# Causal running sums of the tokens: from matrix products in the preparation to VectorE scans inside the attention stage, on eight cores

## Chip, cores and metric

The kernel runs on the eight cores of one Trainium2 chip, one launch for all. The metric is the device time in microseconds (us) of the slowest core. The cores don't exchange data. Two cores share one sequence of the batch: one takes the even tiles of 128 tokens as queries, the other the odd ones, and both hold all keys.

## What is computed

The input x has shape (4, 2048, 256). It is normalised to xn (layer norm without weights), and the output is

```python
x + shaped_attention(xn) + class_attention(xn)
```

shaped_attention (16 heads of 16 channels) uses the tokens themselves as values and mixes three matrices:

```python
shaped = beta * att + alpha * Id - gamma * MC   # att: causal softmax
y = einsum('bhqk,bhkd->bhqd', shaped, v)        # v: xn by heads
```

Id is the identity. MC is the softmax of 10000 * tril, so row t holds 1/(t+1) in its first t+1 columns: its product with v is **the running sum of the tokens up to t, divided by t+1**. The change concerns that term. class_attention is a second attention without a causal mask; tokens fall in two classes by the similarity of their queries to a guide vector (over all four sequences), and attend only within their class. A projection with W_proj and a bias follow it.

## The kernel before

All constants have short names: P = 128 (a tile of tokens, and the partitions), C = 256 channels in KC = 2 chunks, QB = 512 (a block of tokens), TILES = 16 tiles of keys, OWN = 8 tiles of queries. The core's own query tiles are the even ones of its order of tiles: on the second core of a pair the tiles are swapped in pairs by the host.

**prepare** (L214) loads and normalises. TensorE projects eight blocks of tokens for the similarity (L342, jobs `q`), then turns the normalised tokens `xn` into `xn_t`, channels by tokens (L358, jobs `turn`, copied out of PSUM by ScalarE at L399). Its last jobs are `mean` (L361 to L373): for each of the eight query tiles p, the running sum in PSUM, 256 columns wide, in three matrix products: `upto` (a triangle of ones) times tile 2p, `before` (all ones or all zeros, by the core) times tile 2p+1, and `ones` times `acc[p]`, the sum of all tiles before. `acc` is made by GpSimd (L421 to L426). VectorE then adds each result times `share` (-gamma over the count of tokens) to `base`, the output under construction (L502). Before that, VectorE computes the similarity terms of the first eight blocks (`similarity_terms`, L189 to L193: a reciprocal of the root, a refinement, a product). ScalarE ends prepare with 16 copies of `xn` into `v_a` (L403), the causal values' table, where 17 elements per head hold 16 channels and a one. The block of prepare ends when every engine is done; only then does attend begin.

**attend** (L1069) has one list of events, and each engine walks through it in order, doing its part of each. `attend_plan` (L789) makes the list: `main` is in a fixed order, `stream` holds the items of the maxima, and a search merges the two by the costs in `Pace` and `EVENT_COST` (L711). The kinds that matter here:

- A `job` is a product of a block of 512 tokens with 128 columns of a weight, in two halves (`begin` and `job`), 0.88 us each. `JOBS` (L577) starts with six splits, that is keys and queries of the causal half (L635), then the remaining tokens' similarity (`x`, L618) and the class half's values (`v`, L612), then the other splits. A job writes one of three banks (four later), so it waits for the job three before it to be read.
- A split is parted into three bf16 pieces: ScalarE writes the high one (L649), VectorE the rest (L656), ScalarE the middle one (L685), GpSimd the low one (L690), and SyncE stores them (L698) and loads them back in another layout (L519). From the seventh split on, ScalarE copies the bank into `spl["whole"]` and GpSimd takes VectorE's part (L676).
- `dots` and `norms` (L172, L184) and then `terms` on VectorE are the second half of the similarity, in the buffers `root` and `root_t`.
- An `item` is two matrix products of queries by keys into two of three PSUM slots (L1285, with a mask at L1295), and VectorE takes the row maximum of each (L1582). Slots go round; TensorE waits for a slot until it is read. `turn_max`, `turn_o` and others use the same slots.
- `exp` and `pv` are the attention itself: logits (L1353), exponentials on ScalarE (L1498), and their product with the values (L1387).

## Time and profile before

| what | us |
|---|---|
| median of 3 runs | 771.83 |
| fastest and slowest of them | 751.49, 857.61 |
| the profiled execution | 749.93 |
| its span, slowest core (core 7) | 747.8 |
| TensorE busy (96% of the span) | 715.9 |
| VectorE busy (81%) | 607.0 |
| ScalarE busy (64%) | 476.8 |
| GpSimd busy (12%) | 86.8 |

The span goes from the first to the last instruction; the time also holds what lies around it, here 2.1 us. PE is TensorE, DVE VectorE, ACT ScalarE, POOL GpSimd. TensorE's busy time is modelled from pipelined matmuls. An fp32 product stands as two records in the trace, a transpose as one. In a timeline row, the bracket tells how long the engine was idle before and what released it.

### The profile page before, as it was taken

How to read it: one execution, taken by the hardware profiler on the slowest of the kernel's cores; microseconds unless marked ns; L12 is line 12 of the kernel's file. 1: busy time of each engine (PE TensorE's matmuls, PEld its weight loads, DVE VectorE, ACT ScalarE, POOL GpSimd, SP SyncE). 2: the span in 40 equal slices, each digit the busy share in tenths (PEclk: the TensorE clock that was granted, in tenths of full speed). 3: DMA queues.
4: the chain of work that ended last, by engine and by line, in shares of the span. 5: the costliest groups of instructions: out<-in, count | busy, mean ns of one | idle time of the engine just before them, and what ended most of it. 6: DMA issues, size and time to landing. Idle time of an engine off the chain costs nothing.

```text
span 747.8 us, 15475 instructions; the slowest of 8 cores (742.8 to 747.8 us)
## 1 busy us (share of the span) xinstructions
PE 715.9 (96%) x6400; PEld 248.4 (33%) x6400; DVE 607.0 (81%) x1136; ACT 476.8 (64%) x609; POOL 86.8 (12%) x85
## 2 busy tenths in 40 slices
PE   6999999899899999999999999999999999999997
PEld 3365433344324334333332232222322232222333
DVE  3863078788989999999999999999999999999022
ACT  2363323454787677676767767767777767778873
POOL 4252105586000000000000000000000000000000
PEclk9999999999999999999999999999999999999999
DMA  8865876445702404206007000320000000000001
GB/s 200 273 213 107 174 127 113 107 118 148 145 2 43 87 1 90 47 2 135 2 1 134 2 2 1 71 64 1 2 2 2 1 1 3 2 1 1 3 22 35
DMA packets 26653, 46.47 MB, mean 62 GB/s; under 512 B 6008, under 2 KB 16768, under 8 KB 26456
## 3 DMA queue, kind: packets, MB, share of 16 engines
q1 hardware_dynamic: 26072, 43.92, 25.6%
q0 software_dynamic: 512, 1.57, 1.4%
q8 instruction: 50, 0.82, 0.5%
q14 instruction: 19, 0.16, 0.1%
HBM read 32.48 MB, written 10.51 MB: 57 GB/s over the span
## 4 chain that ended last, share of the span: by engine, by line
PE 76%; DVE 11%; ACT 3%; issue 1%; ACTq 0%; DVEq 0%
PE att_o_ps L1387 23%; PE att_score L1353 20%; PE att_slot L1285 15%; DVE att_part_max L1582 8%; PE att_score L618 4%; PE att_score L635 4%; ACT prob L1498 3%; PE att_score L612 2%; PE att_slot L1446 1%; PE att_slot L1436 1%; PE att_score L1338 1%; PE att_o_ps L1381 1%; PE att_slot L1295 1%; PE att_o_ps L172 0%; PE att_score L184 0%
## 5 line engine op out<-in xcount | busy, mean ns | idle before, releaser
L1582 DVE TENSOR_REDUCE att_part_max<-att_slot 128x1 f32<-128x512 f32 (+1 forms) x832 | 504.3, 662 | 50.7 <-PE att_slot L1295 25.6
L1498 ACT ACTIVATE prob<-att_score 128x1024 f32<-128x1024 f32 (+1 forms) x452 | 395.5, 929 | 145.4 <-PE att_score L1353 118.3
L1353 PE MATMUL att_score<-ops_qt,ops_kt 60*128 60x512 bf16 (+7 forms) x1792 | 221.5, 355 | 2.9 <-ACT prob L1498 1.0
L1285 PE MATMUL att_slot<-ops_kt,ops_qt 58*128 58x512 bf16 (+1 forms) x832 | 158.3, 377 | 14.9 <-DVE att_part_max L1582 14.0
L1387 PE MATMUL att_o_ps<-prob,v_f 128*17 128x512 f32 x1024 | 135.0, 598 | 0.0
L1285 PEld LDWEIGHTS att_slot<-ops_kt,ops_qt 58*128 58x128 bf16 x832 | 39.9, 93 | 223.8 <-DVE att_part_max L1582 215.7
L1353 PEld LDWEIGHTS att_score<-ops_qt,ops_kt 60*128 60x128 bf16 (+1 forms) x1792 | 76.4, 95 | 91.3 <-ACT prob L1498 37.8
L1387 PE MATMUL att_o_ps<-prob,v_a 128*17 128x512 f32 (+3 forms) x768 | 80.6, 491 | 0.0
L342 PE MATMUL cls_bank<-ops_kt,w_p 128*128 128x512 f32 x64 | 30.3, 628 | 2.5 <-DMA ops_kt<-in_x_t 1.6
L618 PE MATMUL att_score<-ops_kt,w_p 128*128 128x512 f32 x64 | 31.4, 616 | 0.0
L690 POOL TENSOR_TENSOR prob<-prob 128x512 bf16<-128x512 f32 x24 | 28.2, 1176 | 22.3 <-ACT prob L685 22.3
L1387 PEld LDWEIGHTS att_o_ps<-prob,v_f 128*17 128x17 f32 x1024 | 17.3, 95 | 36.2 <-issue 34.2
L1550 POOL TENSOR_TENSOR base<-base,att_y_sb 128x256 f32<-128x256 f32 x8 | 5.8, 730 | 188.4 <-DVE att_y_sb L1699 188.4
L1476 ACT ACTIVATE ops_qt<-att_score 128x512 f32<-128x512 f32 x16 | 9.6, 597 | 24.1 <-PE att_score L618 24.0
L635 PE MATMUL att_score<-prob,w_f 128*128 128x512 f32 x48 | 24.5, 623 | 0.0
L676 POOL TENSOR_TENSOR prob<-spl_whole,prob 128x512 f32<-128x512 f32 x18 | 22.2, 1232 | 16.6 <-ACT prob L667 15.8
L635 PE MATMUL att_score<-prob,w_a 128*128 128x512 f32 x48 | 21.9, 602 | 1.2 <-PEq L228 1.2
L665 ACT COPY spl_whole<-att_score 128x512 f32<-128x512 f32 x18 | 10.5, 586 | 17.2 <-PE att_score L635 16.7
L1698 DVE RECIPROCAL att_inv<-att_slot 128x16 f32<-128x16 f32 (+1 forms) x20 | 4.7, 233 | 18.4 <-PE att_slot L1446 16.4
L685 ACT CAST prob<-prob 128x512 bf16<-128x512 f32 x24 | 15.0, 625 | 6.7 <-DVE prob L656 5.0
L342 PEld LDWEIGHTS cls_bank<-ops_kt,w_p 128*128 128x128 f32 x64 | 12.5, 200 | 20.2 <-issue 15.9
L1387 PEld LDWEIGHTS att_o_ps<-prob,v_a 128*17 128x17 f32 x768 | 12.8, 95 | 18.4 <-issue 14.2
(161 smaller groups left out, 434.1 us busy)
## 6 DMA issues: line engine op xcount, KB each, us to landing
ops_kt<-in_x_t SPq DMA_DIRECT2D x16, 512.0 KB, 12.1
k_parts<-prob SPq DMA_DIRECT2D x32, 192.0 KB, 2.8
ops_kt<-k_parts SPq DMA_DIRECT2D x16, 384.0 KB, 7.7
ops_kt<-k_parts SPq DMA_DIRECT2D x16, 256.0 KB
q_parts<-prob SPq DMA_DIRECT2D x16, 192.0 KB, 2.8
ops_qt<-q_parts SPq DMA_DIRECT2D x16, 192.0 KB, 8.5
prob<-in_x_own SPq DMA_DIRECT2D x1, 2048.0 KB, 17.2
ops_kt<-k_parts SPq DMA_DIRECT2D x16, 128.0 KB
```

The costliest lines, as they stand in the source:

```text
L342: mm = nc.tensor.matmul(out[:, :], w_c[:, k, m * P:(m + 1) * P], xb[blk][:, k, :], start=(k == 0), stop=(k == KC - 1))
L612: mm = nc.tensor.matmul(out[:, t * C:(t + 1) * C], xn_t[:, k, at:at + P], const["w_f"][:, k, 2 * C:3 * C], start=(k == 0), stop=(k == KC - 1))
L618: mm = nc.tensor.matmul(out, similar["w_c"][:, k, m * P:(m + 1) * P], similar["xb"][blk][:, k, :], start=(k == 0), stop=(k == KC - 1))
L635: mm = nc.tensor.matmul(out, w[:, k, at:at + P], tokens, start=(k == 0), stop=(k == KC - 1))
L676: nc.gpsimd.tensor_tensor(spl["rest"][:, s % REST_RING, :], spl["whole"][:, x % WHOLE_RING, :], split_place(spl, s, 0), ALU.subtract).then ...
L685: nc.scalar.copy(split_place(spl, s, 1), spl["rest"][:, s % REST_RING, :]).then_inc(spl["mid_made"], 1)
L690: nc.gpsimd.tensor_tensor(split_place(spl, s, 2), spl["rest"][:, s % REST_RING, :], split_place(spl, s, 1), ALU.subtract).then_inc(spl["lo ...
L1285: mm = nc.tensor.matmul(slots[:, (k + par) % SLOTS, 0:w], qt[n % BUFS][rows, 2 * a, q0:q0 + P], kt[n % BUFS][rows, 2 * a, kb * QB:kb * QB ...
L1353: mm = nc.tensor.matmul(pair[:, par, lo:QB], kt[n % BUFS][rows, 2 * a + part, j * P:(j + 1) * P], qt[n % BUFS][rows, 2 * a + part, i * QB ...
L1387: mm = nc.tensor.matmul(o_ps[32 * h:32 * h + VW, lo:QB], v[:, j, h0 + h, :], prob[:, s % PRING, h, lo:QB], start=(j == 0), stop=(s in last ...
L1498: nc.scalar.activation(prob[:, s % PRING, heads, lo:QB], score[:, banks, lo:QB], ACT.Exp, scale=SCALE).then_inc(exp_done, 1)
L1582: nc.vector.tensor_reduce(maxima[:, par, a, t, kb:kb + 1], slots[:, (k + par) % SLOTS, 0:w], AX.X, ALU.max).then_inc(slot_used, 1)
```

## The change

The running sums leave prepare. VectorE computes them inside attend from the transposed tokens `xn_t`, where tokens lie along the free axis: four reductions give the sum of each tile (`sums`, beside the first four jobs), a few small operations the sum in front of each query tile (`befores`, beside the fifth), and 16 scans, one for each query tile and chunk of channels, the running sums (`running`, beside eight following jobs). Four events `mean_turn` transpose them back on TensorE into one of the three slots of the maxima, and VectorE adds them to `base` from there. The running sums lie in `spl["whole"]`, `root` and `root_t`, which are free then. In prepare the jobs `mean`, GpSimd's sums `acc` and the additions to `base` go; GpSimd makes the 16 copies of the values' table in ScalarE's place. The planner gets costs for the new events.

```diff
@@ prepare @@
-    jobs += [("mean", pp) for pp in range(OWN // 2)]
...
-            pe.wait_ge(acc_made, OWN - 1)
-            for pp in range(OWN // 2):
-                out = begin(("mean", pp))
-                for half in range(2):
-                    p = 2 * pp + half
-                    dst = out[:, half * C:(half + 1) * C]
-                    nc.tensor.matmul(dst, shape_const(const, "upto"), xn[:, 2 * p, :], start=True, stop=False)
-                    mm = nc.tensor.matmul(dst, shape_const(const, "before"), xn[:, 2 * p + 1, :],
-                                          start=False, stop=(p == 0))
-                    if p:
-                        mm = nc.tensor.matmul(dst, const["ones"][:, :], acc[:, p, :], start=False, stop=True)
-                mm.then_inc(made, 1)
...
-            act.wait_ge(values_set, 2)
-            for t in range(TILES):
-                nc.scalar.copy(v_a[:, t, :, 0:D], xn[:, t, :].rearrange("p (h d) -> p h d", d=D))
...
-            chain = Chain(pool, acc_made)
-            for p in range(1, OWN):
...
-                    chain.link(nc.gpsimd.tensor_tensor(acc[:, p, :], acc[:, p - 1, :], acc[:, 0, :], ALU.add))
+            pool.wait_ge(values_set, 1)
+            for t in range(TILES):
+                nc.gpsimd.tensor_copy(v_a[:, t, :, 0:D], xn[:, t, :].rearrange("p (h d) -> p h d", d=D))
...
-            for pp in range(OWN // 2):
-                n = number[("mean", pp)]
-                dve.wait_ge(made, n + 1)
-                for half in range(2):
-                    p = 2 * pp + half
-                    ins_ = nc.vector.scalar_tensor_tensor(base[:, p, :], bank[n % BANKS][:, half * C:(half + 1) * C],
-                                                          share[:, p:p + 1], base[:, p, :], ALU.mult, ALU.add)
-                ins_.then_inc(free[n % BANKS], 1)
@@ attend_plan @@
-EVENT_COST = {"edges": 2.4, "ends": 1.7, "classes": 1.9, "key_classes": 2.1, "query_classes": 1.4}
+EVENT_COST = {"sums": 1.15, "befores": 1.0, "running": 0.75, "edges": 2.4, "ends": 1.7, "classes": 1.9, "key_classes": 2.1, "query_classes": 1.4}
...
+    beside = {JOBS[x]: [("sums", x)] for x in range(4)}
+    beside[JOBS[4]] = [("befores",)]
+    for x in range(OWN):
+        beside[JOBS[FIRST + x]] = [("running", x)]
+    for x in range(OWN // 2):
+        beside.setdefault(JOBS[FIRST + 2 * x + 2], []).append(("mean_turn", x))
...
-        main += after.get(JOBS[job], [])
+        main += beside.get(JOBS[job], []) + after.get(JOBS[job], [])
...
+        elif kind == "mean_turn":
+            pace.take_slots(kind, event[1:], FULL, 0.22, 0.75, pace.vector + 0.1)
@@ attend @@
+        running = ([spl["whole"][:, x // 2, x % 2 * C:x % 2 * C + C] for x in range(4)]
+                   + [buf[:, x * C:(x + 1) * C] for buf in (root, root_t) for x in range(2)])
...
+                elif kind == "mean_turn":
+                    k, pp = event[1:]
+                    pe.wait_ge(running_made, 2 * pp + 2)
+                    for half in range(2):
+                        for c in range(KC):
+                            at = half * C + c * P
+                            mm = nc.tensor.transpose(slots[:, k % SLOTS, at:at + P],
+                                                     running[2 * pp + half][:, c * P:(c + 1) * P], ident)
+                    mm.then_inc(slot_made, 1)
...
+                elif kind == "sums":
+                    k, part = divmod(event[1], 2)
+                    tokens = xn_t[:, k, part * T // 2:(part + 1) * T // 2].rearrange("p (a t) -> p a t", t=P)
+                    nc.vector.tensor_reduce(tile_sums[:, k, part * OWN:(part + 1) * OWN], tokens, AX.X, ALU.add)\
+                      .then_inc(sums_made, 1)
+                elif kind == "befores":
+
+                    dve.wait_ge(sums_made, 2 * KC)
+                    pairs = tile_sums[:, :, :].rearrange("p c (a two) -> p c a two", two=2)
+                    for c in range(KC):
+                        nc.vector.memset(sums_before[:, c, 0:1], 0.0).then_inc(sums_made, 1)
+                        nc.vector.tensor_tensor_scan(sums_before[:, c, 1:OWN + 1], pairs[:, c, :, 0], pairs[:, c, :, 1],
+                                                     0.0, ALU.add, ALU.add).then_inc(sums_made, 1)
+                    dve.wait_ge(sums_made, 4 * KC)
+                    chain.link(nc.vector.scalar_tensor_tensor(begins[:, :, :], pairs[:, :, :, 1],
+                                                              shape_const(const, "before")[:, 0:1],
+                                                              sums_before[:, :, 0:OWN], ALU.mult, ALU.add))
+                elif kind == "running":
+                    p = event[1]
+                    for c in range(KC):
+                        ins_ = nc.vector.tensor_tensor_scan(running[p][:, c * P:(c + 1) * P],
+                                                            xn_t[:, c, 2 * p * P:(2 * p + 1) * P],
+                                                            sums_before[:, 0, 0:1].broadcast_to([P, P]),
+                                                            begins[:, c, p:p + 1], ALU.add, ALU.add)
+                    ins_.then_inc(running_made, 1)
+                elif kind == "mean_turn":
+                    pp = event[2]
+                    for half in range(2):
+                        p = 2 * pp + half
+                        ins_ = nc.vector.scalar_tensor_tensor(base[:, p, :], slots[:, k % SLOTS, half * C:(half + 1) * C],
+                                                              share[:, p:p + 1], base[:, p, :], ALU.mult, ALU.add)
+                    ins_.then_inc(slot_used, 1)
```

On TensorE, where prepare ends and attend begins, this stood before. `cls_bank` is a PSUM bank of prepare, `att_score` one of the job banks, `ops_kt` the buffers in which the other tokens lie, and the branches mark the end of prepare:

```order
L358 MATMUL cls_bank<-shapes,prob 128x128 x32
L368 MATMUL cls_bank<-prob,shapes 128x256
L369 MATMUL cls_bank<-prob,shapes 128x256
L368 MATMUL cls_bank<-prob,shapes 128x256
L369 MATMUL cls_bank<-prob,shapes 128x256
L372 MATMUL cls_bank<-ops_qt,ones 128x256
```

The last three of these lines then come six times more before the branches, 23 products in all, and attend goes on with 12 halves of L635, 16 of L618, the dots (L172), the values (L612), the norms (L184) and three halves of L618 before the first item. Now:

```order
L354 MATMUL cls_bank<-shapes,prob 128x128 x32
L227 UNCONDITIONAL_BRANCH
L1245 UNCONDITIONAL_BRANCH
L600 MATMUL att_score<-prob,w_a 128x512 x12
L583 MATMUL att_score<-ops_kt,w_p 128x512 x6
L1407 MATMUL att_slot<-shapes,spl_whole 128x128 x4
L583 MATMUL att_score<-ops_kt,w_p 128x512 x4
L1407 MATMUL att_slot<-shapes,spl_whole 128x128 x4
L583 MATMUL att_score<-ops_kt,w_p 128x512 x4
L1407 MATMUL att_slot<-shapes,att_y_sb 128x128 x4
L583 MATMUL att_score<-ops_kt,w_p 128x512 x2
L172 MATMUL att_o_ps<-ops_kt,sim_w_dot 32x512 x8
```

The products are gone, and three of the four turns stand behind the ninth, the eleventh and the thirteenth job; the fourth comes behind the values' job. The first item comes after one half of L583 behind the norms.

On VectorE the same place, before (L193 is the last step of the similarity terms):

```order
L193 TENSOR_TENSOR sim_term<-cls_root,cls_dots 128x512
L502 SCALAR_TENSOR_TENSOR base<-cls_bank,cls_share,base 128x256 x8
L228 UNCONDITIONAL_BRANCH
L1553 UNCONDITIONAL_BRANCH
L1557 CAST att_o_sb<-shapes 128x1024
L656 TENSOR_TENSOR prob<-att_score,prob 128x512 x6
L1582 TENSOR_REDUCE att_part_max<-att_slot 128x1 x24
```

And now, from the fourth of the six rests of splits on (three pairs like the first two lines stand ahead of it):

```order
L621 TENSOR_TENSOR prob<-att_score,prob 128x512
L1605 TENSOR_REDUCE att_tile_sums<-prob 128x8
L621 TENSOR_TENSOR prob<-att_score,prob 128x512
L1612 MEMSET att_sums_before 128x1
L1613 SCALAR_TENSOR_TENSOR att_sums_before<-att_tile_sums 128x8
L1612 MEMSET att_sums_before 128x1
L1613 SCALAR_TENSOR_TENSOR att_sums_before<-att_tile_sums 128x8
L1616 SCALAR_TENSOR_TENSOR att_begins<-att_tile_sums,shapes,att_sums_before 128x16
L621 TENSOR_TENSOR prob<-att_score,prob 128x512
L1622 SCALAR_TENSOR_TENSOR spl_whole<-prob,att_begins,att_sums_before 128x128 x6
L1631 SCALAR_TENSOR_TENSOR base<-att_slot,share,base 128x256 x2
```

L1622 are the scans: six stand between the last rest and the first addition from a slot, ten more in pairs and fours between the later ones. Behind the last norms, the row of half jobs that TensorE has before it is given an item again is one shorter. Before:

```order
L184 MATMUL att_score<-ops_qt,shapes 32x512 x8
L1285 MATMUL att_slot<-ops_kt,ops_qt 128x512 x2
L635 MATMUL att_score<-prob,w_a 128x512 x9
L1285 MATMUL att_slot<-ops_kt,ops_qt 128x512 x2
L635 MATMUL att_score<-prob,w_a 128x512
```

Now:

```order
L184 MATMUL att_score<-ops_qt,shapes 32x512 x8
L1265 MATMUL att_slot<-ops_kt,ops_qt 128x256 x2
L1275 MATMUL att_slot<-ident_halves,mask_exp 128x64 x4
L600 MATMUL att_score<-prob,w_a 128x512 x8
L1265 MATMUL att_slot<-ops_kt,ops_qt 128x512 x2
L600 MATMUL att_score<-prob,w_a 128x512
```

Three more items stand ahead of these norms than before; further on the two orders differ in places in the same way.

## Rows read from the trace of the kernel before

**Rows 1.** The page's head and its row of busy times.

```profile
span 747.8 us, 15475 instructions; the slowest of 8 cores (742.8 to 747.8 us)
...
PE 715.9 (96%) x6400; PEld 248.4 (33%) x6400; DVE 607.0 (81%) x1136; ACT 476.8 (64%) x609; POOL 86.8 (12%) x85
```

**Rows 2.** Stages: busy us of engines (x instructions), granted clock, DMA share, GB/s.

```profile
61.95:94.80 32.85, 32.85 (x102) 13.69 (x102) 4.84 (x7) 12.69 (x22) 8.09 (x8) 1.00 0.80 170
94.80:187.00 92.20, 87.18 (x383) 34.91 (x384) 76.80 (x135) 37.46 (x69) 47.89 (x46) 0.98 0.54 121
187.00:700.00 513.00, 500.04 (x5327) 157.19 (x5324) 479.89 (x881) 375.11 (x443) 6.88 (x9) 1.00 0.16 31
700.00:747.80 47.80, 42.74 (x402) 15.04 (x390) 9.05 (x24) 29.16 (x32) 0.00 (x0) 1.00 0.07 23
```

**Rows 3.** Waits of TensorE, 94.8 to 187 us: us in total, times, longest.

```profile
PE att_slot L1285 <- DVE att_part_max L1582: 5.0, 9, 0.9
```

**Rows 4.** TensorE's timeline, 47 to 73 us: start, us, line, operation [idle <-releaser].

```profile
47.07 3.71 PE L358 MATMUL cls_bank<-shapes,prob 128*128 128x128 f32 x32
50.62 0.60 PE L368 MATMUL cls_bank<-prob,shapes 128*128 128x256 f32 x2
...
60.12 0.59 PE L372 MATMUL cls_bank<-ops_qt,ones 128*128 128x256 f32 x2
61.95 10.54 PE L635 MATMUL att_score<-prob,w_a 128*128 128x512 f32 x24 [1.24 <-PEq L228]
```

**Rows 5.** Timeline of VectorE, 36 to 62 us.

```profile
36.47 2.92 DVE L482 SCALAR_TENSOR_TENSOR base<-prob,alpha,base 128x2048 f32<-128x2048 f32 x1
...
47.91 3.35 DVE L191 RECIPROCAL cls_root<-cls_root 128x512 f32<-128x512 f32 x1 [6.17 <-ACT cls_root L394]
...
53.20 0.69 DVE L159 TENSOR_TENSOR cls_root<-cls_root,cls_root_t 128x512 f32<-128x512 f32 x1
53.93 0.69 DVE L193 TENSOR_TENSOR sim_term<-cls_root,cls_dots 128x512 f32<-128x512 f32 x1
...
60.75 0.88 DVE L502 SCALAR_TENSOR_TENSOR base<-cls_bank,cls_share,base 128x256 f32<-128x256 f32 x2 [1.71 <-PE cls_bank L372]
```

**Rows 6.** Timeline of ScalarE, 51 to 57 us.

```profile
51.59 5.04 ACT L403 COPY v_a<-prob 128x256 f32<-128x256 f32 x16
```

**Rows 7.** GpSimd: timeline from 36 us, then a group by form (busy, mean ns).

```profile
36.52 0.72 POOL L421 TENSOR_TENSOR ops_qt<-prob 128x256 f32<-128x256 f32 x1 [7.06 <-DVE prob L477]
37.32 2.65 POOL L423 TENSOR_TENSOR ops_qt<-prob 128x256 f32<-128x256 f32 x1
...
L1535 POOL CAST ops_qr<-shapes 128x256 bf16<-128x256 f32 x2 | 0.7, 388 | 0.0
```

**Rows 8.** Timeline, 72 to 96 us, of ScalarE, VectorE and GpSimd.

```profile
72.62 0.59 ACT L649 CAST prob<-att_score 128x512 bf16<-128x512 f32 x1 [0.81 <-DMA k_parts<-prob]
...
75.18 0.69 DVE L656 TENSOR_TENSOR prob<-att_score,prob 128x512 f32<-128x512 f32 x1 [1.25 <-ACT prob L649]
95.25 0.76 DVE L1582 TENSOR_REDUCE att_part_max<-att_slot 128x1 f32<-128x256 f32 x2 [19.38 <-PE att_slot L1295]
...
76.68 1.16 POOL L690 TENSOR_TENSOR prob<-prob 128x512 bf16<-128x512 f32 x1 [0.79 <-ACT prob L685]
```

**Rows 9.** VectorE's groups by form: busy us, mean ns.

```profile
L1582 DVE TENSOR_REDUCE att_part_max<-att_slot 128x1 f32<-128x256 f32 x64 | 24.1, 418 | 21.6 <-PE att_slot L1295 21.0
...
L1568 DVE TENSOR_TENSOR att_packed<-att_minus_max,att_high_max 128x16 f32<-128x16 f32 x16 | 2.7, 168 | 0.0
...
L1619 DVE TENSOR_REDUCE att_ends<-y_f 16x2 f32<-16x1024 f32 x1 | 1.2, 1207 | 0.0
```

**Rows 10.** Timeline of VectorE and GpSimd, 128 to 131 us.

```profile
128.51 1.52 DVE L159 TENSOR_TENSOR att_y_sb<-att_y_sb,att_y_t 128x512 f32<-128x512 f32 x1
...
128.15 1.33 POOL L690 TENSOR_TENSOR prob<-prob 128x512 bf16<-128x512 f32 x1
```

**Rows 11.** Waits of TensorE over the whole span.

```profile
PE att_slot L1285 <- DVE att_part_max L1582: 14.0, 40, 0.9
```

25 lines of the change are left out of this document (11 added, 14 removed).

## The prediction

> **What bounds the kernel now.** The page's head comes first: the eight cores span 742.8 to 747.8 us [rows 1], so they are balanced and the page's core, the slowest, speaks for all. Its engine row says TensorE [rows 1]: busy 715.9 of 747.8 us, VectorE 607.0. An average does not say where a change pays, so I cut the span into stages [rows 2]. After 62 us TensorE is idle for only 0.0 + 5.0 + 13.0 + 5.1 = 23 of 686 us; whoever takes work from TensorE, or an idle gap in front of it, gets it back at the end almost one to one. In its list of waits from 94.8 to 187 us [rows 3] the only partner is VectorE: the maxima of the logits (L1582) must leave a slot before the next item may be written. So there VectorE is the second bound; from 61.95 to 94.8 us it is the reverse, TensorE never idle and VectorE busy 4.84 of 32.85 us [rows 2]. That idle VectorE is what the change spends.
>
> The place touched is the end of `prepare`. The last transposes of the tokens end about 50.7 us; then TensorE runs the 23 matrix products of the running sums, and the first product of `attend` starts at 61.95 [rows 4].
>
> **Removed from the end of prepare.** 23 products of 256 columns stand as 46 records, from 50.62 to 60.71 us: 0.2155 us apiece, 9.9 us, at full clock [rows 4]. VectorE adds each of the four results to `base` behind them; the last pair ends at 61.63 and TensorE goes on 0.32 us later [rows 4, 5]. What is late next, with these gone? The block ends when every engine has. TensorE would be done at 50.8, ScalarE has made xn_t when it begins the values' table at 51.6 [rows 6], but VectorE's chain on the similarity root runs from 47.91 to 54.62 us [rows 5] and nothing in the change shortens it. So `attend` begins at 54.62 + 0.32 = 54.94 instead of 61.95: **-7.0 us**. Of the 11.2 us that the stage lost to the running sums only this comes back, since TensorE will stand idle for about 4.1 us behind the reciprocal.
>
> **The values' table on GpSimd.** ScalarE's 16 copies ran from 51.59 to 56.63 us, 0.315 apiece [rows 6]; left there, they would end 2 us behind VectorE. On GpSimd they take the place of the 13 additions and can start at 36.5, when the tokens are normalised [rows 7]. The trace shows no such copy there. From below: a CAST of 256 elements took 0.39 us [rows 7]; from above: an addition of 256 elements took 0.72, and 2.65 where it stood behind VectorE's 2.92 us operation on `base` [rows 5, 7]. I take 0.5: 16 x 0.5 = 8.0, plus 2 us for that one stall, end at 46.5. They are free up to (54.6 - 36.5) / 16 = 1.13 us apiece. **0.0 us**.
>
> **The turns on TensorE.** Each of four `mean_turn` events transposes four squares of 128 x 128 in fp32, in the slots' ring, between the projections of the other tokens. The 32 transposes of L358 took 3.71 us, 0.116 apiece [rows 4]; 16 of them are **+1.9 us**, all on the path, as TensorE has no gap there. Slots are free: the first item comes only behind them.
>
> **The sums and scans on VectorE.** In this stage it has one thing to do: the rests of six splits (0.69 us each), with 1.25 us of idle time before most of them [rows 8]. In each of the first four gaps now stands a reduction of 1024 elements; L1619 took 1.21 us for as many [rows 9]. It fits by 0.04 us. That matters because the chain is tight: a rest frees the bank that TensorE's third job from there writes. The fifth split has 0.8 us of slack in addition, as ScalarE waits there for a store to land [rows 8]. Behind the fifth rest come five small operations, 0.17 to 0.2 us each by rows of their size [rows 9], about 1.0 us, again in a gap of 1.25. For both I write **+0.1 us**, between 0 and 0.6.
>
> The 16 scans of 128 elements are not in the trace. Bounds: below, 0.17 us, what a VectorE operation of 16 elements costs; above, the reciprocal's rate, 3.35 us per 512 elements or 0.84 us [rows 5, 9]. I take 0.42 us, what a maximum over 256 elements takes [rows 9], so an element at half that rate. The first turn waits for four scans. By before's clock they can begin at 75.87, behind the last rest [rows 8], and the turn stands behind nine jobs of 10.54 / 6 = 1.76 us after 61.95 [rows 4], at 77.8. 4 x 0.42 = 1.7, ready at 77.6: no wait. But GpSimd's last L690, 1.16 us, begins at 76.68, in the middle of them [rows 8], and both engines read SBUF. What that does is in the trace: the same tensor_tensor of two SBUF tiles took 0.69 us with GpSimd idle (53.20) and 1.52 us at 128.51, beside GpSimd's additions [rows 5, 10]. A scan can so be held by up to 1.2 us: ready at 78.8, a wait of 1.0. By the extreme prices the wait is 0 or (75.9 + 3.4 + 1.2 - 77.8) 2.7 us. I take **+0.5 us**. The later turns are two jobs and a turn, 4.0 us, apart on TensorE, while four scans and two additions to `base` need 4 x 0.42 + 0.88 = 2.6 us: hidden. Over all VectorE gains 4 x 1.21 + 1.0 + 16 x 0.42 = 12.6 us of work, with the additions to `base` 16, and has 28 idle in the window, so nothing of it should reach the first item.
>
> On this meeting of engines the Trainium skill has a rule (SBUF — State Buffer, "Who interferes with whom"): a VectorE instruction with two SBUF inputs contends with a GpSimd instruction that reads SBUF, and whichever issues first holds the shared pair for its whole length. By that rule the four reductions (one input) are never held and the scans are; the rows at 53.20 and 128.51 agree with it. Without it the wait would be 0, with it up to 1.0 us. The same skill says of the scan (DVE: opcode table, instruction layouts, handler registers and perf-mode slots, "6. Datapath and trigger behaviour") that it runs at half throughput, which no row here shows; at that rate the estimate would be 0.3 to 0.4 us for 128 elements, and the wait unchanged.
>
> **What follows behind.** Orders from there on come out a little differently. The first item of maxima now stands two half jobs (1.76 us) earlier: it moves by -7.0 + 1.9 + 0.6 - 1.8 = -6.3 us, its first maximum from 95.25 [rows 8] to about 88.9. Its operands move with the splits, by -7.0, so the transfers keep their distance. As VectorE is the second bound until 187, its larger lead takes a part of TensorE's 5.0 us of idle time there [rows 2, 3]; at most 1.7, I take **-0.5 us**. Behind the last norms VectorE runs a second chain of reciprocal and refinement, at least the 6.7 us of the first [rows 5], while no slot comes free; TensorE is covered there by nine half jobs before and eight now, so a loss of up to 0.9 is within my range. From 187 us the work is the same, and the order differs in places only.
>
> **Sum.** -7.0 + 0.0 + 1.9 + 0.1 + 0.5 - 0.5 = -5.0 us. The profiled execution took 749.93 us (span 747.8). 749.9 - 5.0 = **745 us**, 0.7% less. The median of the three runs shown is 771.83, but the fastest took 751.49, like the profiled one; my number is for such executions. About 2% (15 us) is what a measurement of this kernel tells from no change.
>
> **Rivals.**
> 1. *The wait moves from prepare into attend.* Scans at the reciprocal's 0.84 us and held by GpSimd: first turn 2.7 us late, then 4 x 0.84 + 0.88 = 4.2 against 4.0 us per turn, 0.8 more in all; the rests late by 0.6. -7.0 + 1.9 + 4.1 = -1.0: **749 us**. For it: a gap of 1.25 for an operation of 1.21. Against it: rings of three banks.
> 2. *VectorE was the bound of the items.* Then the lead of the first item counts, not TensorE's sum, and the gain is 6.3 to 7: **743 us**. For it: all of TensorE's waits from 94.8 to 187 are for VectorE [rows 3]. Against it: they are 5.0 of 92 us.
> 3. *The new order costs.* 40 waits of TensorE for the maxima sum to 14.0 us over the span [rows 11]. A plan made for other costs with half as much again eats 5 to 7 us: **751 us**. For it: items stand in other places throughout. Against it: their number and size are the same.
> 4. *GpSimd becomes the end of prepare (slower).* The copies write 16 pieces of 16 elements with a gap behind each. At the stalled price of 2.65 us apiece they end at 36.5 + 42.4 = 78.9, and `attend` begins 17.3 us later than before; with the turns and waits 749.9 + 17.3 + 1.9 + 0.1 = **769 us**. It decides from (61.6 - 2.5 - 36.5) / 16 = 1.4 us apiece on. Against it: additions, which read twice as much, take 0.72 when nobody disturbs them [rows 7].
>
> **How the numbers follow.** Forecast (742.5 to 747.5 us) 0.52; rival 1 0.18; rival 2 0.14; rival 3 0.10; rival 4 0.06. The range runs from 741 (rival 2 with no wait at the scans) to 752 (rivals 1 and 3) and leaves rival 4 and the ends out. Faster by over 2% would need 15 us, more than the whole stage of the running sums holds: 0.02. Slower by over 2% is most of rival 4: 0.04. Within 2%: 0.94.
>
> **What would show it.** Right: `attend`'s first product near 54.9 us, with the similarity term on VectorE ending 0.3 us before; GpSimd's 16 copies ended by 48; the first maximum near 88.9; four groups of transposes of 0.46 us; scans of 0.3 to 0.5 us, one near the first turn held longer. Wrong: a first product behind 55.5 (another engine ended prepare), a TensorE wait over 1.5 us at a turn, rests of splits more than 1.94 us apart, or waits for maxima well above 14 us in all. The forecast fails as a whole if TensorE's idle time after 187 us changes by more than 3 us.

## The result, and the profile after

Over all executions the changed kernel takes 754.61 us at the median, the kernel before 751.61. The ratio is **1.0037, 95% interval 1.0021 to 1.0054**: about 2.8 us slower, where 5 us faster was forecast. Executions in which a die ran at a lower clock are left out of every ratio here. The profiled execution took 754.88 us. Its page's head and busy times:

```profile
span 753.1 us, 15428 instructions; the slowest of 8 cores (742.4 to 753.1 us)
...
PE 714.6 (95%) x6370; PEld 244.6 (32%) x6370; DVE 618.1 (82%) x1161; ACT 472.3 (63%) x593; POOL 82.5 (11%) x88
```

VectorE has 11 us more work [rows 1]. TensorE is busy for only 1.3 us less, although the edit takes 9.9 us of products away and adds 1.9 us of transposes; the rest of that gain went into work at a lower clock, as the next rows show. One core takes 742.4 us and another 753.1; before they lay between 742.8 and 747.8. The list of cores (span and mean granted clock) shows what goes with it. Before, seven cores had a clock of 1.000 and one 0.998.

```profile
core 1: 742.4 us, clock 0.998
...
core 5: 753.1 us, clock 0.989
...
core 7: 751.9 us, clock 0.991
```

**The end of prepare, as forecast.** TensorE's timeline of the changed kernel (core 5) has the place of [rows 4]:

```profile
48.01 3.71 PE L354 MATMUL cls_bank<-shapes,prob 128*128 128x128 f32 x32
55.86 13.41 PE L600 MATMUL att_score<-prob,w_a 128*128 128x512 f32 x24 [4.14 <-PEq L227]
69.10 5.31 PE L583 MATMUL att_score<-ops_kt,w_p 128*128 128x512 f32 x12
74.25 0.60 PE L1407 MATMUL att_slot<-shapes,spl_whole 128*128 128x128 f32 x4
```

`attend` starts at 55.86 us. The forecast had 54.94; in this run the chain on the root also began 0.93 us later than in [rows 5], at 48.84. From the start of that chain to the first product it is 7.02 us, before 14.04: the term of -7.0 is exact. (The first product stands behind 55.5 us, where the prediction wanted to see another engine at the end of prepare; it is VectorE's chain all the same, only begun later.) VectorE's timeline shows what ends the stage and what the new work costs:

```profile
48.84 3.35 DVE L191 RECIPROCAL cls_root<-cls_root 128x512 f32<-128x512 f32 x1 [8.70 <-ACT cls_root L377]
...
54.87 0.69 DVE L193 TENSOR_TENSOR sim_term<-cls_root,cls_dots 128x512 f32<-128x512 f32 x1
...
63.05 0.69 DVE L621 TENSOR_TENSOR prob<-att_score,prob 128x512 f32<-128x512 f32 x1 [0.97 <-ACT prob L614]
63.66 1.21 DVE L1605 TENSOR_REDUCE att_tile_sums<-prob 128x8 f32<-128x1024 f32 x1
65.00 0.69 DVE L621 TENSOR_TENSOR prob<-att_score,prob 128x512 f32<-128x512 f32 x1
...
71.50 3.21 DVE L1622 TENSOR_TENSOR_SCAN spl_whole<-prob,att_begins,att_sums_before 128x128 f32<-128x128 f32 x6
74.89 0.87 DVE L1631 SCALAR_TENSOR_TENSOR base<-att_slot,share,base 128x256 f32<-128x256 f32 x2 [0.18 <-PE att_slot L1407]
```

The reductions take 1.21 us and the rests follow each other by 1.94 to 1.95 us, on the edge that the prediction drew. Six scans take 3.21 us, one of them beside GpSimd's operation, and the later ones 0.42 us apiece (pairs of 0.83 to 0.85). GpSimd's timeline, for the copies that [rows 6] had on ScalarE:

```profile
36.02 7.82 POOL L399 COPY v_a<-prob 128x256 f32<-128x256 f32 x16 [7.03 <-DVE prob L450]
```

That is 0.49 us apiece where 0.5 was taken, ended at 43.8 us. Up to here every estimate held, except that nobody priced the number in TensorE's bracket, 4.14 us of idle time.

**What was not forecast: the clock.** Windows of the same core (each engine's busy us and instructions, then the granted clock):

```profile
54.00:58.00 4.00, 2.14 (x3) 1.14 (x4) 2.18 (x4) 0.00 (x0) 0.00 (x0) 0.60 0.12 43
58.00:60.00 2.00, 2.00 (x3) 0.71 (x3) 0.00 (x0) 0.35 (x1) 0.00 (x0) 0.50 1.02 106
60.00:62.00 2.00, 2.00 (x4) 0.87 (x3) 1.73 (x2) 0.85 (x2) 0.23 (x1) 0.59 0.89 152
62.00:66.00 4.00, 4.00 (x10) 1.71 (x9) 2.91 (x5) 1.89 (x4) 2.09 (x2) 1.00 0.77 162
```

Behind the 4.1 us of idle time TensorE is granted half its clock (1.2 instead of 2.4 GHz), on all eight cores: for about 6.8 us on cores 0 and 5, for about 3.4 us on the other six. Behind the 1.24 us of before it was not. The first 24 records of splits take 13.41 us here instead of 10.54 [rows 4], and 12.23 us on core 1, one of the six. The first maximum comes at 91.75 us instead of the 88.9 that was forecast. From the start of the root's chain it is 4.4 us earlier than before; in the run with full clock here (e1 below, core 5) it is 6.5, against 6.3 forecast.

**What was not forecast: the items.** TensorE's waits between 60 and 200 us (total, times, longest), then over the whole span:

```profile
PE att_slot L1265 <- DVE att_part_max L1571: 7.2, 12, 1.4
```

```profile
PE att_slot L1265 <- DVE att_part_max L1571: 14.8, 40, 1.4
```

The same rows of before are 5.7, 11, 0.9 and [rows 11] 14.0, 40, 0.9. In the stretch just behind the second similarity chain the clock falls a second time, here on five cores (0, 3, 4, 5, 7), before on one. Core 5:

```profile
136.00:138.00 2.00, 2.00 (x6) 0.40 (x4) 1.57 (x3) 0.00 (x0) 1.03 (x1) 0.68 0.66 174
138.00:140.00 2.00, 2.00 (x4) 0.50 (x2) 1.29 (x2) 0.00 (x0) 0.00 (x0) 0.50 0.74 196
```

**What was not forecast: a stop near the end.** TensorE's timeline of core 5 at 697 us:

```profile
697.64 1.35 PE L1333 MATMUL att_score<-ops_qt,ops_kt 60*128 60x512 bf16 x8
698.95 1.01 PE L1361 MATMUL att_o_ps<-prob,v_f 128*17 128x8 f32 x105
702.57 0.33 PE L1361 MATMUL att_o_ps<-prob,v_f 128*17 128x8 f32 x23 [2.62 <-issue]
702.83 0.67 PE L1435 MATMUL att_slot<-shapes,att_o_sb 128*128 128x128 f32 x4
703.43 1.89 PE L1333 MATMUL att_score<-ops_qt,ops_kt 60*128 60x512 bf16 x8
```

In the middle of a run of 128 records (64 fp32 products of 8 columns), which wait for nothing, TensorE stands still for 2.6 us, and the next eight logits take 1.89 us instead of 1.05 (half clock again). Cores 2, 5 and 7 have this, the other five have not; before none had.

Three suspects, then: the clock behind the gap, the order, and the stop. All experiments are small edits of the changed kernel or of the one before, timed in five rounds against the kernel before on the same chip; e1 to e4 shared one chip, e5 to e8 a second, e9 and e10 a third, e11 and e12 a fourth.

### The profile page after: what moved, and what is told of

The parts are those of the page before. It is cut to its first block, busy times and chain, and to the rows that moved or that the text cites. A ratio compares the mean times of both kernels' runs of the same rounds, so it can differ in the third digit from the quotient of the medians.

```text
span 753.1 us, 15428 instructions; the slowest of 8 cores (742.4 to 753.1 us)
## 1 busy us (share of the span) xinstructions
PE 714.6 (95%) x6370; PEld 244.6 (32%) x6370; DVE 618.1 (82%) x1161; ACT 472.3 (63%) x593; POOL 82.5 (11%) x88
## 4 chain that ended last, share of the span: by engine, by line
PE 76%; DVE 11%; ACT 4%; issue 2%; ACTq 0%
PE att_o_ps L1367 23%; PE att_score L1333 20%; PE att_slot L1265 15%; DVE att_part_max L1571 8%; PE att_score L600 4%; PE att_score L583 4%; ACT prob L1487 4%; PE att_score L577 2%; PE att_slot L1435 1%; PE att_slot L1425 1%; PE att_score L1318 1%; PE att_o_ps L1361 1%; PE att_slot L1275 1%; PE att_o_ps L172 0%; PE att_score L184 0%
## 5 line engine op out<-in xcount | busy, mean ns | idle before, releaser
L1265 PE MATMUL att_slot<-ops_kt,ops_qt 58*128 58x512 bf16 (+1 forms) x832 | 158.3, 377 | 15.8 <-DVE att_part_max L1571 14.8
L583 PE MATMUL att_score<-ops_kt,w_p 128*128 128x512 f32 x64 | 32.1, 617 | 0.0
L600 PE MATMUL att_score<-prob,w_a 128*128 128x512 f32 x48 | 26.4, 699 | 4.1 <-PEq L227 4.1
```

Of the source, the lines that this page charges most:

```text
L583: mm = nc.tensor.matmul(out, similar["w_c"][:, k, m * P:(m + 1) * P], similar["xb"][blk][:, k, :], start=(k == 0), stop=(k == KC - 1))
L600: mm = nc.tensor.matmul(out, w[:, k, at:at + P], tokens, start=(k == 0), stop=(k == KC - 1))
L1265: mm = nc.tensor.matmul(slots[:, (k + par) % SLOTS, 0:w], qt[n % BUFS][rows, 2 * a, q0:q0 + P], kt[n % BUFS][rows, 2 * a, kb * QB:kb * QB ...
```

## The experiments

**1. Gap filled** (e1). Four fp32 products of `ones` by the tokens stand behind the last transposes of prepare. Their results are not read.

```diff
+    jobs += [("warm", x) for x in range(4)]
...
+            for x in range(4):
+                nc.tensor.matmul(begin(("warm", x))[:, :], const["ones"][:, :],
+                                 xn[:, 2 * x:2 * x + 2, :].rearrange("p t c -> p (t c)"), start=True, stop=True)
```

> The changed kernel with four idle-filling products of 512 columns on TensorE behind the turns of prepare, whose results nobody reads. Theory A (clock): in the changed kernel TensorE is idle for 4.1 us at the end of prepare, its granted clock falls to half a little later, and the first products of attend take 6.5 us for eight records where 3.5 would do. Then here the clock stays at 1.00 from 50 to 65 us on all eight cores, attend's first product still comes near 55 us, and the time falls by 3 us against the changed kernel, to about 751 us (ratio to before 0.997 to 1.001). Theory B (order): the loss sits in the new order of items around the similarity terms at 120 to 140 us; then the time stays at the changed kernel's ratio of 1.004. Theory C (scans hold up the splits): likewise no change.

**2. The order of before** (e2). The plan is made as if the new events did not exist, and they are then put beside their jobs: items and jobs stand as in the kernel before. **3.** Both edits (e3).

```diff
-        main += beside.get(JOBS[job], []) + after.get(JOBS[job], [])
+        main += after.get(JOBS[job], [])
...
+    for event in events:
+        placed.append(event)
+        if event[0] == "job":
+            placed += placed_beside.get(JOBS[event[1]], [])
```

(The numbers of the slots are counted anew for the turns.)

> The changed kernel, but the plan is made without the new events and these are then put in beside their jobs, so that all items stand where they stood before the change. Theory A: the clock still falls at the start of attend on all cores; only what follows it can change, time within 1 us of the changed kernel. Theory B: TensorE's waits for maxima from 60 to 200 us go back from 7.2 to 5.7 us, the second fall of the clock near 135 us (five of eight cores in the changed kernel, one before) becomes rare, and the time falls by 1.5 to 3 us, ratio 0.999 to 1.002.

> Both edits together. If A and B hold and add up, neither stretch shows a fall of the clock, and the time is what was forecast for the change, 5 us under before: ratio 0.992 to 0.995. If only A holds, it equals e1_filled_gap; if only B holds, e2_old_order. If it is not below 0.997, a third cause remains, such as the 2.6 us stall of TensorE's queue near 700 us that three cores of the changed kernel show.

| kernel | ratio to before | 95% interval |
|---|---|---|
| changed kernel | 1.0037 | 1.0021 to 1.0054 |
| e1, gap filled | 0.9987 | 0.9972 to 1.0002 |
| e2, order of before | 0.9998 | 0.9981 to 1.0015 |
| e3, both | 0.9942 | 0.9920 to 0.9963 |

e3 is the change with the gain that was forecast: 0.9942 of 751.6 is 4.4 us less, and nothing of the change's own work is taken out of it. Its timeline of TensorE (core 7) and its waits for maxima over the span:

```profile
48.46 3.71 PE L355 MATMUL cls_bank<-shapes,prob 128*128 128x128 f32 x32
52.01 3.60 PE L359 MATMUL cls_bank<-prob,ones 128*128 128x512 f32 x8
56.32 7.96 PE L604 MATMUL att_score<-prob,w_a 128*128 128x512 f32 x18 [0.70 <-PEq L228]
```

```profile
PE att_slot L1281 <- DVE att_part_max L1587: 14.1, 40, 0.9
```

Full clock behind the gap on all cores, and the waits of before. e1 alone has full clock there too and still the waits 14.8, 40. So the change's terms are right in sum, and 7 to 8 us were lost elsewhere. But e1 took away the stop at the end as well (128 records in 1.21 us on all cores), which idle time at 52 us can't explain. The filled gap is therefore two edits in one, and its 3.8 us (1.0037 to 0.9987) are not the price of the gap.

**4. Before without the running sums** (e4). The kernel before, with the 23 products, GpSimd's sums and the additions to `base` left out (the gamma term is missing from the output) and the values' table copied by GpSimd; its order of attend is untouched.

```diff
-    jobs += [("mean", pp) for pp in range(OWN // 2)]
...
+            for t in range(TILES):
+                nc.gpsimd.tensor_copy(v_a[:, t, :, 0:D], xn[:, t, :].rearrange("p (h d) -> p h d", d=D))
```

> The kernel before with the running sums left out altogether (so the gamma term is missing from the output) and the values' table copied by GpSimd, in before's order. It prices the gap alone. Without a clock effect it would gain 7.0 us (ratio 0.9907). Theory A: the clock falls at the start of attend and takes 3 us of it, ratio 0.993 to 0.996; against e2_old_order it is faster by the 1.9 us of turns, and by more only if scans and reductions hold somebody up.

Measured: 1.0008 (0.9991 to 1.0025), so leaving out a whole stage gave nothing. Its trace has the same two faults: half clock behind the gap, and on seven of eight cores a stop in the same run of 128 records, now behind 122 of them. TensorE's timeline of core 2:

```profile
695.75 1.16 PE L1348 MATMUL att_o_ps<-prob,v_f 128*17 128x8 f32 x122
699.09 0.24 PE L1348 MATMUL att_o_ps<-prob,v_f 128*17 128x8 f32 x6 [2.18 <-issue]
```

The place moved by 17 records from the 105 of the changed kernel. This kernel lacks the 16 transposes of the turns in front of it, a load and a multiplication each, and two instructions of TensorE's sequencer: 34 instructions, or 17 records. Counted over everything that the trace has of TensorE (matmuls, weight loads, sequencer), exactly 12219 instructions stand ahead of the stop in the changed kernel, in e2 and in e4, on every core that has it. So it sits at a fixed count of TensorE's instructions, not at a time. e4 also has a second stop of 1.3 to 2.0 us near 437 us on all cores, right behind another such run; 7099 instructions stand ahead of it, which is 12219 less 20 times 256. By the count it is of the same kind, and e4 pays for two stops, so its ratio is no price of the gap.

**5 and 6. Four products earlier** (e5 on the changed kernel, e6 on e2). Four products of 8 columns go to the very start, where TensorE waits for the weights in any case. They shift that count by eight records, so that it falls behind 97 or 98 of the 128; gap and half clock stay.

```diff
+            for x in range(4):
+                nc.tensor.matmul(bank[BANKS - 1][:, 0:8], const["ones"][:, :], const["ones"][:, 0:8],
+                                 start=True, stop=True)
             pe.wait_ge(w_in, 16)
```

> The changed kernel with four tiny fp32 products (8 columns) on TensorE at the very start, in the time in which it waits for the first weights. TensorE's stream of instructions is so as long as in e1_filled_gap, but the gap at the end of prepare stays open. Theory D (queue): the stall of 2.1 to 2.8 us near 700 us comes at a fixed count of TensorE's instructions, behind 105 of the 128 tiny products of L1361 in the changed kernel and e2, behind 122 in e4, which has 32 fewer ahead; four more products move the place to 97, where e1 and e3 had none. Then here it is gone, while the clock still falls to half at the start of attend on all eight cores: ratio 1.000 to 1.003. If filling the gap was what removed the stall, it is still there on three or more cores and the ratio is 1.004 as in the changed kernel.

> e2_old_order with the same four tiny early products: old order, gap open, place of the queue's stall moved. Theory D: no stall near 700 us; the clock falls at the start of attend on all cores and costs 1.5 to 3 us there; ratio 0.996 to 0.999, between e2 (1.000) and e3 (0.994). The distance to e3 is then the price of the open gap by itself, and the distance to e2 that of the stall.

Measured: e5 0.9995 (0.9986 to 1.0005), e6 0.9949 (0.9937 to 0.9962). In neither does any core stop near 700 us. TensorE's timeline of e5, core 3:

```profile
698.19 1.21 PE L1364 MATMUL att_o_ps<-prob,v_f 128*17 128x8 f32 x128
699.40 0.63 PE L1438 MATMUL att_slot<-shapes,att_o_sb 128*128 128x128 f32 x4
```

**The stop costs** 1.0037 - 0.9995 = 0.0042 with the new order and 0.9998 - 0.9949 = 0.0049 with the old: 3.2 and 3.7 us. Each ratio is to the kernel before on its own chip; the intervals leave the two prices open by some 1.5 us. They are also net. With the count moved by eight records, e1, e3, e5 and e6 lose about 0.9 us at another such place near 526 us, which before, the changed kernel and e2 pass almost freely. TensorE's timeline of e3, core 2:

```profile
526.67 0.61 PE L1349 MATMUL att_score<-ops_qt,ops_kt 60*128 60x512 bf16 x4 [0.96 <-issue]
```

Here 8891 instructions stand ahead, 12219 less 13 times 256. So the best kernel below has a small stop of the same kind too, and a filler of another length might do without both; that was not tried.

**The gap's clock costs** what is left between early products and a filled gap: 0.9995 - 0.9987 and 0.9949 - 0.9942, or 0.6 and 0.5 us. Both differences are smaller than the intervals and were taken across two chips, so the ratios alone can't tell them from nothing. The traces can: from the start of attend to the end of the span, the cores of e3 that keep full clock to about 740 us need 686.6 to 687.2 us, and those of e6 with 3.4 us of half clock behind the gap 687.5 to 688.0, which is 0.9 us more. With 6.8 us of it, and one further fall near 735 us in both, it is 690.8 and 690.9 against 688.5 and 688.6, or 2.3 us more. The half clock delays the first 24 records of splits by 1.4 to 2.9 us, and jobs and items behind them, which have slack towards transfers and VectorE, catch a part of it up.

**7. Stop brought back** (e7: e3 with 60 such early products). With the four of the filled gap that is 64 products more than in e2, or 256 instructions at four each.

> e3_old_order_filled with 60 tiny early products, so that together with the four of the gap 64 products, or 256 instructions of TensorE (two loads and two multiplications each), stand ahead that the changed kernel does not have. Theory D with a period of 256 instructions (the page's instruction queue moved 0.82 MB in 50 pieces, 16.4 KB each): the stall near 700 us is back behind 105 of the 128 products on some cores although the gap is filled, most of them show a fall of the clock behind it, ratio 0.996 to 1.000. If there is no such period or the gap was the cause, ratio as in e3, 0.994, as TensorE would have been waiting for the weights at that time anyway.

The stop came back on seven of eight cores, behind 106 of 128, 2.3 to 2.6 us long. TensorE's timeline of core 6, there and at the start:

```profile
1.00 25.77 PE L327 MATMUL cls_bank<-ones 128*128 128x8 f32 x120 [1.00 <-POOL ones L394]
...
713.75 1.02 PE L1380 MATMUL att_o_ps<-prob,v_f 128*17 128x8 f32 x106
717.38 0.32 PE L1380 MATMUL att_o_ps<-prob,v_f 128*17 128x8 f32 x22 [2.60 <-issue]
```

So 256 instructions more put the stop back to where e2 and the changed kernel have it (105 of 128): 12476 instructions stand ahead of it, one more than 12219 + 256. The place is 75 in the kernel before and 97 or 98 in e1, e3, e5 and e6, without a stop, and 105, 105, 106 and 122 in the changed kernel, e2, e7 and e4, with one. As a measure of time the run failed, as its forecast of 0.996 to 1.000 did: its ratio is 1.0247 (1.0233 to 1.0261), since the early products were not small at all, 0.215 us a record, and held the first weights' product until 26.6 us instead of the 3.9 to 5.2 of e3. From the start of attend on it can be compared: three cores with the stop and 3.4 us of half clock behind it need 690.5 to 690.9 us, those of e3 without either 686.6 to 687.2. That is some 4 us on a core, in line with the net price from e5 and e6.

**8. Table by ScalarE again** (e8: e3 with the values' table copied by ScalarE).

> e3_old_order_filled with the values' table copied by ScalarE again, as before the change. Its 16 copies begin when xn_t is made, near 52 us, and take 5.0 us, so prepare ends near 57 instead of 55 us: attend's first product 2.0 us later, ratio 0.996 to 0.998. The rest of the gap behind the four products is then 2.5 us; whether the clock falls behind it is open: if it does, ratio up to 1.001. If the table's place did not matter, the ratio stays 0.994.

Measured: 0.9972 (0.9962 to 0.9982), 2.2 us more than e3. ScalarE's timeline of core 2 ends the stage, 2.7 us behind TensorE's last product instead of 0.7:

```profile
52.12 5.05 ACT L390 COPY v_a<-prob 128x256 f32<-128x256 f32 x16
```

So moving the copies is worth the 2 us that the prediction named for leaving them: from the root's chain to attend's first product it is 9.02 us here and 7.02 in e3.

**9 to 12. What in the order costs?** From event 379 of 1303 on, the two plans are the same; the new one puts three more items ahead of the second similarity chain and eight instead of nine half jobs behind its norms. Behind the chain the first wait for a maximum is 1.45 us in e1 and 0.85 in e3. Each of these kernels moves one half job ahead of one item.

```diff
+    at = events.index(("begin", 28))      # e9, on e1; e10: ("job", 28), on e3
+    events[at - 1], events[at] = events[at], events[at - 1]
...
+    at = events.index(("job", 28))        # e11, on e1; e12: ("begin", 29), on e3
+    events.insert(at - 1, events.pop(at))
```

> The filled gap with the new order, and in it one swap: the ninth half job behind the second similarity chain is issued ahead of the next item instead of behind it, so that TensorE has nine half jobs (7.9 us) of cover there as in the old order, not eight. From event 379 of 1303 on the two orders are the same, so the new order's price of 3.4 us (filled gap 0.9987 against old order with filled gap 0.9942) must arise ahead of it. Theory A (the cover is the price: the first wait behind the chain is 1.45 us with eight and 0.85 with nine, and on four of eight cores TensorE's clock falls to half behind it): the wait is 0.6 to 0.9 us, no core's clock falls between 125 and 142 us, and the time comes 1.5 to 3 us back, 0.995 to 0.997. Theory B (the three items that stand ahead of the terms are the price, since they delay the chain and all maxima behind it): the wait shrinks, but the time stays at 0.998 to 1.000.

> The best version so far (old order, filled gap) with the same swap once more: ten half jobs (8.8 us) behind the second similarity chain. If TensorE's wait there (0.85 us) counts for itself, it goes, and the time falls by up to 0.8 us: 0.993 against 0.9942. If VectorE is the bound of that stretch until 187 us, which the waits for maxima around it say, the wait only moves to the following items: 0.994 to 0.996, and the waits for maxima stay at 5.7 to 5.8 us between 60 and 200 us.

These two gave no ratio, and only their traces are used. They show that the edit missed its place: the item that the half job overtakes finds its slots free, and the one behind it waits as before, 1.65 us (e9) and 1.05 (e10). Hence the next two.

> The filled gap with the new order, and one half job more in front of the item that really waits. Behind the second similarity chain the item next to the eight half jobs finds its two slots free; it is the second item, behind the ninth half job, that waits 1.45 us for a maximum. The last swap moved a half job past the first of them only, so nothing more stood in front of the waiting one, and the wait stayed (1.65 us). Now the tenth half job is moved past the second item: ten in front of the waiting one, as in the old order (wait 0.85 us). Theory A (this wait of 1.45 us, and the clock that falls behind it on four of eight cores, is a large part of the new order's 3.4 us): wait about 0.6 us, no core's clock falls between 125 and 142 us, time 0.996 to 0.9975 instead of 0.9987. Theory B (the delay of the whole chain by three items is the price, VectorE being the bound there): the wait shrinks to about 0.6, the next ones grow by as much, the time stays within 0.0015 of 0.9987, and the first exponential stays 131 us behind the start of attend.

> The best version (old order, filled gap, 0.9942) with one half job more in front of the item that waits 0.85 us behind the second chain, eleven instead of ten. By theory A that wait goes and the time falls to 0.993 to 0.994; by theory B the following waits for maxima grow by as much (5.7 to 5.8 us in all between 60 and 200 us stay), and the time stays within 0.001 of 0.9942.

Measured: e11 1.0002 (0.9991 to 1.0013), e12 0.9964 (0.9951 to 0.9977). e12 is 0.0022 above e3, where both theories had it within 0.001 or faster; three of its cores have the fall of the clock that is told next, against none in e3, and as e3 ran on another chip and the intervals overlap, no more is read from it. TensorE's timeline of e11, core 0:

```profile
128.98 0.39 PE L1272 MATMUL att_slot<-ops_kt,ops_qt 58*128 58x512 bf16 x2 [0.59 <-DVE att_part_max L1578]
130.17 0.39 PE L1272 MATMUL att_slot<-ops_kt,ops_qt 58*128 58x512 bf16 x2 [0.80 <-DVE att_part_max L1578]
131.37 0.39 PE L1272 MATMUL att_slot<-ops_kt,ops_qt 58*128 58x512 bf16 x2 [0.81 <-DVE att_part_max L1578]
132.60 0.39 PE L1272 MATMUL att_slot<-ops_kt,ops_qt 58*128 58x512 bf16 x2 [0.78 <-DVE att_part_max L1578]
```

The long wait is gone, but there is one wait more, and their sum over the span stays 14.8 us: VectorE is the bound, and work put in front only moves the waiting. Theory A, that this one wait is the price, falls: without the wait the kernel is no faster. Worse, four items wait in a row, and now the clock falls between 125 and 145 us on seven cores. Windows of e1, core 0, where the fall is long:

```profile
126.00:130.00 4.00, 2.75 (x6) 0.60 (x6) 2.81 (x5) 1.03 (x2) 3.66 (x4) 0.71 0.79 207
130.00:134.00 4.00, 2.43 (x12) 0.88 (x10) 3.56 (x6) 1.17 (x3) 2.26 (x2) 0.50 0.44 113
```

Over the profiles, the cores with such a fall are these:

| order | kernels, cores of 8 with a fall at 125 to 145 us |
|---|---|
| of before | before 1, e2 1, e3 0, e6 2, e8 1 |
| new | changed 5, e1 4, e5 3, e9 5, e11 7 |
| of before, half job moved | e12 3 |

5 of 40 against 24 of 40. In e11 the one core without it needs 688.6 us from the start of attend to its end, the seven with it 690.1 to 692.4. There is a third place: 3.4 us of half clock that begin between 734 and 745 us, on 9 of the 40 cores with the order of before (3 of them in e3, none before) and on 22 of the 40 with the new one. In e3 it makes 688.5 to 688.6 us of 686.6 to 687.2, and four of the seven cores of e11 have it too. The rest of the price is the lateness itself. Of cores that have neither this fall nor one near the end (core 5 each; us):

| kernel | attend starts | first exponential | distance | span less start |
|---|---|---|---|---|
| e3, order of before | 55.59 | 183.1 | 127.5 | 686.7 |
| e1, new order | 54.32 | 185.3 | 131.0 | 688.2 |

The attention itself begins 3.5 us later, of which some 1.5 us is left at the end. **The order costs** 0.9987 - 0.9942 = 0.0045 and 0.9995 - 0.9949 = 0.0046, 3.4 us, and 1.0037 - 0.9998 = 0.0039, 2.9 us, with the stop in both kernels. About 1.5 of it is the lateness. That the rest comes from the falls on the cores that end last is argued from these counts, not isolated. How it divides exactly, and whether it is the three items ahead or something else in the 300 events that differ, was not tried and stays open.

## Why the prediction was wrong

The direction and the time were wrong: 745 us forecast, about 754.5 measured, outside the range of 741 to 752.

- *Removed from the end of prepare* (-7.0): measured -7.02 from the start of the root's chain. Right.
- *The values' table* (0.0): 0.49 us a copy, ended nearly 12 us ahead of VectorE. Right; e8 shows 2.2 us for the other choice.
- *Turns, sums, scans* (+1.9, +0.1, +0.5): the scans took the 0.42 us that were assumed, the rests held their pace, and the first turn waited 0.34 us (e3, core 5). Right in size.
- *Sum of these and the -0.5* (-5.0): e3, which has all of this work, gained 4.4 us.
- *"TensorE will stand idle for about 4.1 us"*: seen and given no price, a term put at nothing without a reason. It was followed by half clock on every core, for 3.4 or 6.8 us; measured net, 0.9 or 2.3 us by cores, and 0.5 to 0.6 us in the ratios.
- *"What follows behind"* (-0.5): wrong in sign. It asked whether VectorE's lead would shorten waits, and let "orders come out a little differently" pass without following the three items ahead of the second chain. Measured: +3.4 us. Rival 3 named the place but priced it by the sum of waits (14.0 to 14.8, which is under 1 us); what was paid for was the later start of the exponentials (1.5 us) and, as far as the counts of cores show, the clock behind several waits in a row.
- *"From 187 us the work is the same"*: true of the work and wrong of the time. The stop, 3.2 to 3.7 us, depends on how many instructions stand ahead, and the change has 60 fewer (23 fp32 products of four, less 16 transposes of two). The prediction had no row for it, since no core of before stopped. Its own alarm for this stretch, TensorE's idle time behind 187 us changing by more than 3 us, stayed silent: 19.9 us on core 5 against 18.0 on core 7 of before, since the loss is partly a stop and partly work at half clock, which counts as busy.

The steps from the changed kernel over e5 and e1 to e3 are 3.2 + 0.6 + 3.4 = 7.2 us. They add up to the distance between the two by construction, so the sum proves none of them; each rests on its own edit and trace. The other 0.6 us of the 7.8 between -5.0 and +2.8 is what e3 itself lacks to the forecast, inside its interval. With the changed kernel's count of instructions the stop came and with e3's it went, so that e3 lands so near the forecast is in part luck. Rivals 1 and 2 fell (no wait over 0.4 us at a turn; VectorE's lead was not passed on), and so did rival 4.

The version to keep is e3, the change with the order of before and the gap filled: 0.9942 of before, 0.9905 of the change as made. e6, at 0.9949, can't be told from it.

## What to carry to other kernels

When a change gives an idle stretch to TensorE or alters the number of its instructions, look for its price everywhere behind, not only at the edit: list cores and clocks first, then compare single cores by landmarks counted from a common start. When a planner orders the work, give the new work and the new order one experiment each, since a correct edit can be sunk by the plan that it triggers. And before taking a gain from a filler instruction, run one that changes only the count: here most of what "filling the gap" gave was a stop 640 us later that happened to go.

## What the runs showed of the hardware

- **A wait for instructions, at every 256th of them, where TensorE gets there too soon.** The stops of TensorE that the profiles put down to "issue" and that are over 0.35 us, 84 in all, stand at one place of 256: the count of TensorE's instructions ahead leaves 187 (188 in e7, 189 in e5 and e6) when divided by 256. The instruction queue has one packet of 16.4 KB for each 256 of them, 50 on each core and 51 in e7. This is the row of the page of the changed kernel for the whole execution, 0.82 MB in 50 packets:

```profile
q8 instruction: 50, 0.82, 0.5%
```

  On its core 5 the packet begins to move at 699.98 us, 4.3 us behind the first of the 256 instructions before the stop, and has landed at 701.25; TensorE goes on at 702.57. In all 22 stops near 700 us TensorE goes on 1.3 to 1.5 us behind the landing. On the cores of the changed kernel, e2, e4 and e7 that don't stop there, the packet landed 1.8 to 2.3 us before TensorE came. So what TensorE stands for is this packet. In the changed kernel and e2 it starts 4.1 to 4.3 us behind the first of the 256 where there is a stop and 0.8 to 1.4 us where there is none; why it is late on some cores stays open. The 256 instructions before the place take 4.1 us or less in the kernels that stop there, 5.0 us or more in the others. A place deep in a dense run is not enough: the changed kernel passes one behind 113 or 114 records of 128 near 438 us, the kernel before one behind 116 or 117, both without a stop. The Trainium skill (Runtime: NRT & Kernel Launch, "Instruction fetch mechanics") has TensorE's instructions fetched in blocks of 16 KiB, 256 instructions, while the block before is executed, and calls the cost mostly hidden. The trace agrees in size and count, and with "mostly": of the 50 crossings of a core at most two cost anything over 0.35 us, but one of them cost over 3 us of the kernel's time.
- **Half clock behind 4.1 us of idle time**, for about 3.4 or 6.8 us, on all eight cores of the changed kernel, e2, e4, e5 and e6; none behind 1.24 us (before) or 0.70 (e1, e3); on four of eight behind 2.7 us (e8). By e6 against e3, 0.9 us were left of the shorter and 2.3 of the longer at the end of the span.
- **A product of 8 columns with 128 columns of weights is not small in fp32.** At the start it took 0.215 us a record (e7, 120 records in 25.77 us); the four records of 256 columns right behind took 2.05 us, 0.51 us each, though such a record took 0.2155 us in [rows 4]. In the dense run, with 17 columns of weights in place of 128, 1.21 us for 128 is 0.009 us a record.
